# A hybrid decoder in one program: how the two FP4 feed-forward layers are entered

## The chip, the cores and the metric

The kernel runs on one core of a Trainium2 chip. The metric is the device time of one execution in microseconds (us), lower is better. A core has TensorE (PE, matrix products and transposes into the eight PSUM banks), VectorE (DVE), ScalarE (ACT), GpSimd (POOL) and SyncE (SP, which here only issues DMAs). Each works through its own instructions in the order in which they were written; between engines there are only semaphores.

## The reference, cut to what matters

Eight residual sublayers follow each other on x of 2 batches x 1024 tokens x 128 channels. Each takes the layer norm of x and adds its result to x:

```
x = x + attn_a(ln(x))   # 8 heads, causal, with decay and level weights, an output norm
x = x + ffn(ln(x))      # the "first layer" below
x = x + attn_b(ln(x))   # rotary softmax attention, 16 heads
x = x + ffn(ln(x))      # the same weights again: the "second layer"
x = x + ...             # linear attention, butterfly, two-point attention, butterfly

def ffn(x):             # w_gate, w_up: 352 x 128; w_down: 128 x 352
    gate, up = fp4_linear(x, w_gate), fp4_linear(x, w_up)
    return fp4_linear(silu(gate) * up, w_down)
def fp4_linear(x, w):   # both rounded to FP4 in blocks of 16 with a scale each
    return fp4(x) @ fp4(w).T
```

## The kernel before

The 2048 tokens are 16 tiles of 128, four tiles are a group. X holds x, XN its layer norm, XNT the transposed tokens (128 channels x 2048).

**First attention.** For each batch a folding stage (`prep`) makes 16 products of 1024 columns, two matmuls each, into three pairs of PSUM banks (0 to 5); ScalarE copies them out, in the second batch in turn with VectorE. Then come eight token tiles with eight heads each: scores, weights, transposes, values. The values of a tile add up in bank 6 or 7; VectorE normalises them, adds them to X and counts the tile in `x_ready[1]`.

**A feed-forward layer** (`ffn(f)`, f = 0 or 1) goes over eight pairs of tiles. For pair p, TensorE makes gate and up products into banks 0 to 3 (`gate_up`, L962); ScalarE takes Silu of the gates (L1504); VectorE multiplies by the ups (L2068) and rounds the hidden block to FP4 in eight more operations; GpSimd subtracts and scales (L2331, L2336, `quantise`); TensorE transposes that (L976) and multiplies it by the down weights (L988); VectorE adds the result to X. The work list of VectorE and GpSimd is `q_jobs`: hidden blocks ("h", p) and groups of tokens ("x", g). Groups 0 and 1 of the tokens are rounded early, during the attention ahead; groups 2 and 3 stand between the hidden blocks.

**How a layer is entered.** After the last values of the attention VectorE finishes the last tile, GpSimd takes the inverse deviations of the last group (`inverse_deviation`), ScalarE applies them (`layer_norm_finish`, L1370), copies the transposed first tokens from bank 4 to XNT (`evac_xt`, L1365) and, in the first layer, the transposed weights from banks 0 to 2 to WGUT and WDT (L1492 to L1495). Only then does the first `gate_up` run. TensorE transposes tokens (L950) and weights (L928, L931) directly behind the last values.

**Rotary attention and the second layer.** Maxima of the scores (L2126, VectorE), exponentials (L1567, ScalarE) and value products (L1097) run after a written list (`PLAN`). At its end ScalarE copies out the last sums (L1576), TensorE transposes them (L1117), VectorE divides; TensorE transposes two groups (L1124), ScalarE copies them (L1579), TensorE makes the output products (L1129), VectorE adds them to X (L2164) and takes statistics for two groups. GpSimd then makes two inverse deviations, ScalarE loads the Silu table (L1361) and norms both groups, the second behind the first Silu.

Of the kernel before, what the change touches and what calls it, by code (L numbers as in the profile page):

```python
# [21 lines left out]
P = 128  # L22
# [49 lines left out]
def build(nc, a, out, stop=8):  # L72
    ctx = ExitStack()
    with ctx:
# [127 lines left out]
        LG_BANK = [4, 5, 0, 1]  # L202
        GATE_SUMS_AT, GATE_ROWS_AT = 3, 4
# [260 lines left out]
        LAST_S1 = [e for e in PLAN if e[0] == "s1"][-1]  # L464

# [238 lines left out]
        def _(pe):  # L704
# [55 lines left out]

            def prep(b):
                for r, (kind, k) in enumerate(prep_items(b)):
                    n = b * NPREP + r
                    if n == GATE_SUMS_AT:
# [106 lines left out]
            def attend_small(b):  # L871
# [4 lines left out]
                for T in range(b * NI, b * NI + SMALL):  # L876
                    if T >= 2:
                        pe.wait_ge(x_ready[1], T - 1)
                    mm(bank(6 + T % 2, D), XNT[:, P * T:P * T + P], ident, start=True, stop=False, skip_group_check=True)
# [37 lines left out]

            def ffn(f):
# [3 lines left out]
                def weight_transposes():  # L922

                    pe.wait_ge(q_done, 2)
                    for c in range(6):
                        o = (c // 3) * BANK + (c % 3) * P
                        n = FCH[c % 3]
                        nc.tensor.transpose(PS[:, o:o + n], FWR[0:n, c, :], ident[0:n, 0:n])  # L928
                    for c in range(3):
                        n = FCH[c]  # L930
                        last = nc.tensor.transpose(PS[0:n, 2 * BANK + P * c:2 * BANK + P * c + P],  # L931
                                                   FWD[:, P * c:P * c + n], ident)
                    last.then_inc(ffw_psum, 1)
                    pe.wait_ge(ffw_ready, 3)

# [17 lines left out]
                def gate_up(p):  # L953
# [3 lines left out]
                    if n >= 1:  # L957
                        pe.wait_ge(h_ready, n)
                    for t in range(2):
# [63 lines left out]
            def rotary_attention():  # L1023
# [96 lines left out]

                pe.wait_ge(d_left, len(D_AT))
                for n, g in enumerate(range(NG // NB, NG)):
                    for t in range(GROUP):
                        last = nc.tensor.transpose(bank(n)[:, P * t:P * t + P], AO[:, GROUP * g + t, :], ident)  # L1124
                    last.then_inc(ao_psum, 1)
                for n in range(NG // NB):
                    pe.wait_ge(ao_ready, n + 1)
                    for t in range(GROUP):
                        last = mm(bank(6 + n)[:, P * t:P * t + P], AOT[:, n, P * t:P * t + P], BWO,  # L1129
                                  start=True, stop=True)  # L1130
                    last.then_inc(bo_psum, 1)
# [219 lines left out]
        def _(act):  # L1351
# [97 lines left out]

            for b in range(NB):  # L1450
                for r, (kind, k) in enumerate(prep_items(b)):
                    n = b * NPREP + r
                    if n == GATE_ROWS_AT:
# [29 lines left out]
            def ffn(f):  # L1483
# [3 lines left out]
                load_table(ACT.Silu)  # L1487
                layer_norm_finish(k_ln, NG - 1 if f == 0 else NG // NB)
                evac_xt(k_ln, 0, 4)
                if f == 0:  # L1490
                    act.wait_ge(ffw_psum, 1)
                    nc.scalar.copy(WGUT[:].rearrange("p (c n) -> p c n", c=2),  # L1492
                                   PS[:, 0:2 * BANK].rearrange("p (c n) -> p c n", c=2)[:, :, 0:FF]).then_inc(ffw_ready, 1)
                    nc.scalar.copy(WDT[:, 0:2, :].rearrange("p c n -> p (c n)"), bank(2, 2 * P)).then_inc(ffw_ready, 1)
                    nc.scalar.copy(WDT[0:FCH[2], 2, :], bank(2, 3 * P, FCH[2])[:, 2 * P:]).then_inc(ffw_ready, 1)  # L1495
                for p in range(NT // 2 + 2):
                    n = f * (NT // 2) + p
                    if p < NT // 2:
# [5 lines left out]
                        nc.scalar.activation(SG[p % 2], gates, ACT.Silu).then_inc(sg_ready, 1)  # L1504
                    if f == 0 and p == 0 and stop >= 6:
# [22 lines left out]
            def rotary_attention():  # L1528
# [19 lines left out]
                for e in PLAN:  # L1548
# [13 lines left out]
                    elif kind == "s2":  # L1562
# [4 lines left out]
                        nc.scalar.activation(PSLOT[n % NP], slot, ACT.Exp).then_inc(a_left, 1)  # L1567
                    elif kind == "aoT":
                        nc.scalar.copy(AOT0, slot[:, 0:BANK]).then_inc(a_left, 1)
                    elif kind == "pv" and e[2] == NI - 1:  # L1570
# [5 lines left out]
                        nc.scalar.copy(OS[:, c, :], bank(PV_BANK)).then_inc(os_ready, 1)  # L1576
                for n in range(NG // NB):
                    act.wait_ge(ao_psum, n + 1)
                    nc.scalar.copy(AOT[:, n, :], bank(n)).then_inc(ao_ready, 1)  # L1579
# [126 lines left out]
        def _(dve):  # L1706
# [324 lines left out]
            def ffn(f):  # L2031
# [23 lines left out]
                for kind, k in q_jobs(f):  # L2055
# [14 lines left out]
                    quantise(f, kind, k)  # L2070
                    if kind == "h" and k >= 2:
# [10 lines left out]
            def rotary_attention():  # L2082
# [78 lines left out]
                for n, g in enumerate(range(NG // NB, NG)):  # L2161
                    dve.wait_ge(bo_psum, n + 1)
                    xg = X[:, GROUP * g:GROUP * g + GROUP, :].rearrange("p t d -> p (t d)")
                    tt(xg, xg, bank(6 + n), ALU.add).then_inc(x_ready[3], GROUP)  # L2164
                    if stop > 3:
                        layer_norm_start(3, g)
# [140 lines left out]
        def _(pool):  # L2307
# [73 lines left out]
            for T in range(NT):  # L2381
# [8 lines left out]
                if stop > 1 and T - 1 in EARLY_X:  # L2390
                    quantise(0, "x", EARLY_X.index(T - 1))
# [6 lines left out]
            def ffn(f):  # L2398
# [4 lines left out]
                else:  # L2403
                    for k in range(NG // NB):
                        quantise(1, "x", k)
                    for g in range(NG // NB, NG):
                        inverse_deviation(3, g)
# [252 lines left out]
```

## Time and profile before

| what | value |
|---|---|
| median of 3 runs | 1173.93 us (1172.97 to 1176.37) |
| profiled execution, its own time | 1177.56 us |
| its span, first to last instruction | 1175.8 us |
| busy: TensorE, VectorE, ScalarE, GpSimd | 85%, 80%, 55%, 44% of the span |
| chain that ended last, by engine | TensorE 49%, VectorE 29%, issue 7%, GpSimd 5%, DMA 5%, ScalarE 4% |
| folding of the second batch | 237.8 to 265.4 us |
| first layer, from the last values to its end | 459.9 to about 550 us |
| second layer, from the last values to its end | 938.6 to about 1020 us |

Busy shares are means over stages with different limits, so what bounds an entrance is read from the timelines of its own stretch. A busy TensorE is not at its peak, since matmuls are pipelined. In the timelines a matmul of 32-bit floats counts as two instructions (x8 is four matmuls).

### The profile page before, as it was taken

Reading aid. Unit: us, or ns where it says so; the run is one execution under the profiler, and the core shown is the slowest. Engines: PE = TensorE matmul, PEld = TensorE weight load, DVE = VectorE, ACT = ScalarE, POOL = GpSimd, SP = SyncE. Lnnn points to the kernel's source line nnn. Section 1 sums busy time; section 2 is a strip of 40 time slices with the busy share of each in tenths; the row PEclk is TensorE's granted clock in tenths of the full one; section 3 lists DMA queues with packets and bytes.
Section 4 is the critical chain, followed back from the end, with each engine's and each line's share of the span. In section 5 each row is a group of like instructions: output and inputs, shape, how many; then the busy total and the mean of one; then the engine's idle time right before and its main releaser. Section 6 shows DMA issues by size and latency. Waiting matters only on the chain.

```text
span 1175.8 us, 19152 instructions
## 1 busy us (share of the span) xinstructions
PE 1003.6 (85%) x6123; PEld 587.5 (50%) x6123; DVE 945.9 (80%) x2455; ACT 645.9 (55%) x1083; POOL 512.0 (44%) x786
## 2 busy tenths in 40 slices
PE   6979999996888996667899999999999857688878
PEld 4467777745676875445322222232222235466756
DVE  5688997728999964799999999989999669777562
ACT  3644545423444553224378898878888822354343
POOL 1255444203545531354485565777352325504331
PEclk9999999997999999888589999999999979899979
DMA  6733222403332201000000001112110000000001
GB/s 183 250 138 117 72 71 72 178 38 121 110 112 89 72 1 55 13 1 1 1 1 1 1 2 36 55 37 73 37 37 20 1 25 1 1 1 2 1 0 37
DMA packets 50409, 60.57 MB, mean 52 GB/s; under 512 B 2154, under 2 KB 46098, under 8 KB 49812
## 3 DMA queue, kind: packets, MB, share of 16 engines
q1 hardware_dynamic: 50324, 59.51, 15.4%
q8 instruction: 44, 0.72, 0.3%
q14 instruction: 41, 0.34, 0.1%
HBM read 40.56 MB, written 18.94 MB: 51 GB/s over the span
## 4 chain that ended last, share of the span: by engine, by line
PE 49%; DVE 29%; issue 7%; POOL 5%; DMA 5%; ACT 4%; DVEq 0%; POOLq 0%; ACTq 0%
DVE BIG L2126 7%; PE PS L1097 7%; PE PS L1073 7%; PE PS L823 6%; PE PS L794 5%; PE PS L1083 3%; PE PS L813 3%; DMA MID<-skew 2%; PE PS L1273 2%; PE PS L782 2%; PE PS L785 2%; PE PS L1060 2%; DMA skew<-MID 2%; DVE MID L1849 2%; PE PS L1289 2%
## 5 line engine op out<-in xcount | busy, mean ns | idle before, releaser
L2126 DVE TENSOR_REDUCE BIG<-PS 128x1 f32<-128x512 f32 x512 | 319.1, 683 | 23.8 <-PE PS L1073 22.1
L1567 ACT ACTIVATE MID<-PS 128x1024 f32<-128x1024 f32 x193 | 192.0, 1026 | 37.1 <-PE PS L1083 35.5
L1073 PE MATMUL PS<-MID 64*128 64x512 bf16 x512 | 165.4, 404 | 7.5 <-DVE BIG L2126 3.5
L1083 PE MATMUL PS<-MID 64*128 64x512 bf16 x512 | 126.4, 388 | 2.8 <-ACT MID L1567 2.0
L1073 PEld LDWEIGHTS PS<-MID 64*128 64x128 bf16 x512 | 38.3, 94 | 172.3 <-DVE BIG L2126 148.7
L1097 PE MATMUL PS<-MID,BIG 128*32 128x512 f32 x772 | 114.6, 609 | 0.2
L2359 POOL TENSOR_TENSOR MID<-MID 128x256 f32<-128x256 f32 x64 | 49.7, 777 | 131.8 <-ACT MID L1414 131.8
L794 PE MATMUL PS<-BIG,XNT 128*128 (+4 forms) x256 | 101.2, 518 | 0.0
L823 PEld LDWEIGHTS PS<-BIG,MID 128*128 128x128 f32 x832 | 97.3, 192 | 6.4 <-issue 3.8
L823 PE MATMUL PS<-BIG,MID 128*128 (+1 forms) x832 | 98.1, 275 | 0.0
L962 PE MATMUL PS<-WGUT,XNT 128*128 128x352 f32 x128 | 55.6, 591 | 48.5 <-DVE MID L2068 34.4
L1411 ACT ACTIVATE MID<-BIG,GT 128x512 f32 (+7 forms) x64 | 56.7, 886 | 69.1 <-DVE MID L1864 68.9
L2372 POOL TENSOR_TENSOR MID<-MID 128x256 f32<-128x256 f32 (+1 forms) x64 | 45.1, 713 | 102.5 <-ACT MID L1440 75.3
L1428 ACT COPY MID<-PS 128x512 f32<-128x512 f32 (+3 forms) x128 | 58.1, 505 | 57.4 <-PE PS L813 57.3
L813 PE MATMUL PS<-CST,MID 128*128 128x128 f32 x416 | 57.0, 276 | 11.2 <-DVE MID L1896 10.4
L2331 POOL TENSOR_TENSOR MID<-MID 128x704 f32<-128x704 f32 (+1 forms) x20 | 31.9, 1594 | 77.6 <-DVE MID L1799 76.1
L962 PEld LDWEIGHTS PS<-WGUT,XNT 128*128 128x128 f32 x128 | 29.6, 243 | 67.5 <-issue 46.6
L1504 ACT ACTIVATE MID<-PS 128x704 f32<-128x704 f32 x16 | 12.1, 758 | 92.9 <-PE PS L962 92.9
L2544 POOL CAST BIG<-BIG 128x16 bf16<-128x16 f32 x16 | 4.1, 257 | 133.7 <-DVE BIG L2116 133.7
L794 PEld LDWEIGHTS PS<-BIG,XNT 128*128 128x128 f32 x256 | 44.2, 193 | 31.2 <-issue 31.2
L813 PEld LDWEIGHTS PS<-CST,MID 128*128 128x128 f32 x416 | 47.8, 142 | 21.4 <-issue 16.8
L2365 POOL TENSOR_TENSOR MID<-MID 128x128 f32<-128x128 f32 x128 | 56.6, 463 | 0.0
(324 smaller groups left out, 2266.0 us busy)
## 6 DMA issues: line engine op xcount, KB each, us to landing
skew<-MID SPq DMA_DIRECT2D x16, 1024.0 KB, 4.7
MID<-skew SPq DMA_DIRECT2D x16, 1024.0 KB, 5.4
BIG<-sums SPq DMA_DIRECT2D x2, 2048.0 KB, 11.9
MT<-in_L_ffn_up_weights SPq DMA_DIRECT2D x5, 512.0 KB, 3.7
NW<-in_L_ffn_down_weights SPq DMA_DIRECT2D x5, 512.0 KB, 3.7
BIG<-sums SPq DMA_DIRECT2D x4, 512.0 KB, 4.8
BIG<-sums SPq DMA_DIRECT2D x2, 1024.0 KB, 7.5
NW<-in_L_ffn_up_weights SPq DMA_DIRECT2D x4, 512.0 KB, 3.6
```

The costliest lines, as they stand in the source:

```text
L794: last = mm(PS[:, 1024 * k + c:1024 * k + c + w], XNT[:, P * T:P * T + P], KZ[:, bass.ds(2 * it + k, 1), c:c + w].rearrange("p o s -> p (o ...
L813: last = nc.tensor.transpose(bank(4 + bk)[:, P * jj:P * jj + P], A[:, k, P * j:P * j + P], ident)
L823: last = mm(bank(6 + T % 2, D), AT[:, k, P * j:P * j + P], V[:, j, bass.ds((2 * it + k) * D, D)], start=False, stop=False, skip_group_chec ...
L962: last = mm(bank(2 * c + t, FF), XNT[:, P * T:P * T + P], WGUT[:, FF * c:FF * c + FF], start=True, stop=True)
L1073: mm(d_bank(D_AT[e]), Q1T[u % 2][rows, h // 2, P * i:P * i + P], KT[u % 2][rows, h // 2, BANK * c:BANK * c + BANK], start=True, stop=True) ...
L1083: last = mm(slot[:, BANK * k:BANK * k + BANK], KT[u % 2][rows, r, P * j:P * j + P], Q2T[rows, r, BANK * c:BANK * c + BANK], start=True, st ...
L1097: last = mm(bank(PV_BANK)[32 * h:32 * h + 32, :], VG[:, u % 2, j, h, :], slot[:, BANK * (h % 2):BANK * (h % 2) + BANK], start=(j == 0), st ...
L1411: nc.scalar.activation(E[:, k, 0:P * i].rearrange("p (j s) -> p j s", j=i), GB[:, 0:i, bass.ds(h, 1), :].rearrange("p j o s -> p j (o s)") ...
L1428: nc.scalar.copy(AT[:, k, BANK * hf:BANK * hf + w], bank(4 + bk, w)).then_inc(tr_ev[bk], 1)
L1567: nc.scalar.activation(PSLOT[n % NP], slot, ACT.Exp).then_inc(a_left, 1)
L2126: nc.vector.reduce_max(MX[:, u % 2, i, h, c:c + 1], d_bank(n), AX.X).then_inc(d_left, 1)
L2365: ptt(E[:, k, s:s + P], E[:, k, s:s + P], WT[:, k, P * c:P * c + P], ALU.mult).then_inc(ew_ready, 1)
```

## The change

Weights and first tokens of the first layer are transposed in the folding stage of the second batch, at its items 4, 7, 10 and 13, through bank 6, and copied out there by ScalarE. For the first tokens, GpSimd rounds group 0 one tile earlier. So the first layer's `gate_up(0)` stands directly behind the last values; its Silu stands ahead of the norm of the last group. In the second layer the first tokens are transposed directly behind the last sums (`first_tokens`), `gate_up(0)` stands ahead of the output products (`output_products`), the Silu table is loaded behind the last exponential, VectorE does hidden block 0 ahead of the two residuals and their statistics, GpSimd finishes that block ahead of the two inverse deviations, and ScalarE norms both groups behind the first Silu. In the second layer's list token groups 2 and 3 stand behind hidden blocks 1 and 3 instead of 0 and 2. TensorE's line numbers shift: L950, L962 and L823 become L983, L997 and L853.

TensorE, folding of the second batch (MT and NW are the folded weights, MID holds the feed-forward weights). Before:

```order
L823 MATMUL PS<-BIG,MID 128x128 x16
L782 MATMUL PS<-XNT,MT 128x512 x16
L785 MATMUL PS<-NW,XNT 128x512 x16
L853 MATMUL PS<-BIG,XNT 128x128 x4
L879 MATMUL PS<-CST,XNT 128x128
```

And now:

```order
L812 MATMUL PS<-XNT,MT 128x512 x8
L785 MATMUL PS<-CST,MID 128x128 x2
L785 MATMUL PS<-CST,MID 128x96
L812 MATMUL PS<-XNT,MT 128x512 x6
L785 MATMUL PS<-CST,MID 128x128 x2
L785 MATMUL PS<-CST,MID 128x96
L812 MATMUL PS<-XNT,MT 128x512 x2
L815 MATMUL PS<-NW,XNT 128x512 x4
L782 MATMUL PS<-CST,MID 128x128 x2
L782 MATMUL PS<-CST,MID 96x128
L815 MATMUL PS<-NW,XNT 128x512 x6
L776 MATMUL PS<-CST,XN 128x128 x4
```

Thirteen transposes stand between the 32 folding products, and six products of 512 columns follow the last of them.

TensorE, from the last values to the first products of the first layer. Before:

```order
L823 MATMUL PS<-BIG,MID 128x128 x16
L950 MATMUL PS<-CST,XN 128x128 x4
L928 MATMUL PS<-CST,MID 128x128 x2
L928 MATMUL PS<-CST,MID 128x96
L931 MATMUL PS<-CST,MID 128x128 x2
L931 MATMUL PS<-CST,MID 96x128
L962 MATMUL PS<-WGUT,XNT 128x352 x4
L940 MATMUL PS<-CST,BIG 128x128 x4
```

And now:

```order
L853 MATMUL PS<-BIG,MID 128x128 x16
L997 MATMUL PS<-WGUT,XNT 128x352 x4
L973 MATMUL PS<-CST,BIG 128x128 x4
L997 MATMUL PS<-WGUT,XNT 128x352 x4
L983 MATMUL PS<-CST,XN 128x128 x4
```

The transposes are gone from here, and the butterfly's transposes (L940, now L973) stand right behind the first products.

ScalarE, from the last exponentials of rotary attention into the second layer. Before:

```order
L1567 ACTIVATE MID<-PS 128x1024 x7
L1576 COPY XNT<-PS 128x512
L1579 COPY XNT<-PS 128x512 x2
L1361 ACT_TABLE_LOAD
L1361 ACTIVATE unused<-CST 1x1
L1370 ACTIVATE XN<-X,nmr,rs_y 128x128 x4
L1365 COPY XNT<-PS 128x512
L1504 ACTIVATE MID<-PS 128x704
L1370 ACTIVATE XN<-X,nmr,rs_y 128x128 x4
L1504 ACTIVATE MID<-PS 128x704
```

And now:

```order
L1608 ACTIVATE MID<-PS 128x1024 x7
L1392 ACT_TABLE_LOAD
L1392 ACTIVATE unused<-CST 1x1
L1619 COPY XNT<-PS 128x512
L1396 COPY XNT<-PS 128x512
L1623 COPY XNT<-PS 128x512 x2
L1543 ACTIVATE MID<-PS 128x704
L1401 ACTIVATE XN<-X,nmr,rs_y 128x128 x8
L1543 ACTIVATE MID<-PS 128x704
```

The table load moves ahead of the copy of the last sums; all eight norms stand between the first and the second Silu.

The diff, cut to its core. The tables:

```diff
+        FFN_AT = {NPREP + 4: "gate", NPREP + 7: "up", NPREP + 10: "down", NPREP + 13: "tokens"}
...
-                if p % 2 == 0 and p // 2 + 2 < NG:
+                if p % 2 == f and p // 2 + 2 < NG:
                     jobs.append(("x", p // 2 + 2))
```

On TensorE:

```diff
+            def ffn_weights(what):
+                if what == "gate":
+                    pe.wait_ge(q_done, 2)
+                    pe.wait_ge(x_ready[1], NI - 1)
+                elif what == "tokens":
+                    pe.wait_ge(ffw_ready, 3)
+                    pe.wait_ge(q_done, q_index(0, "x", 0) + 1)
+                else:
+                    pe.wait_ge(ffw_ready, 1 if what == "up" else 2)
...
+            def first_tokens():
+                pe.wait_ge(q_done, q_index(1, "x", 0) + 1)
+                for t in range(GROUP):
+                    last = nc.tensor.transpose(bank(4)[:, P * t:P * t + P], XE[:, t, :], ident)
+                last.then_inc(xt_psum[3], 1)
...
                     if n >= 1:
                         pe.wait_ge(h_ready, n)
+                    else:
+                        pe.wait_ge(weighted, 2 + NT * H)
...
+                    if p < 2:
+                        pe.wait_ge(x_ready[k_ln], NT)
...
-                x_transposes(0)
-                if f == 0:
-                    weight_transposes()
                 for p in range(NT // 2 + 2):
                     if p < NT // 2:
                         gate_up(p)
+                    if f == 1 and p == 0:
+                        output_products()
                     if f == 0 and p == 0 and stop >= 6:
                         butterfly_columns()
```

On ScalarE:

```diff
+            def ffn_weights(what):
+                if what == "tokens":
+                    evac_xt(1, 0, 6)
+                    return
+                act.wait_ge(ffw_psum, 1 + ("gate", "up", "down").index(what))
+                if what == "gate":
+                    nc.scalar.copy(WGUT[:, 0:FF], bank(6, FF)).then_inc(ffw_ready, 1)
...
                         nc.scalar.activation(SG[p % 2], gates, ACT.Silu).then_inc(sg_ready, 1)
+                    if p == 0:
+                        layer_norm_finish(k_ln, NG - 1 if f == 0 else NG // NB)
...
+                        if e == LAST_S2:
+                            load_table(ACT.Silu)
```

On VectorE:

```diff
                     quantise(f, kind, k)
+                    if f == 1 and kind == "h" and k == 0:
+                        for n, g in enumerate(range(NG // NB, NG)):
+                            dve.wait_ge(bo_psum, n + 1)
...
+                            tt(xg, xg, bank(6 + n), ALU.add).then_inc(x_ready[3], GROUP)
+                            layer_norm_start(3, g)
```

On GpSimd:

```diff
-                if stop > 1 and T - 1 in EARLY_X:
-                    quantise(0, "x", EARLY_X.index(T - 1))
+                if T == EARLY_X[0]:
+                    quantise(0, "x", 0)
+                if T - 1 == EARLY_X[1]:
+                    quantise(0, "x", 1)
...
                     quantise(f, kind, k)
+                    if f == 1 and kind == "h" and k == 0:
+                        for g in range(NG // NB, NG):
+                            inverse_deviation(3, g)
```

## Rows read from the trace of the kernel before

**Rows 1.** VectorE's waits, first layer: line waited for, us, times, longest.

```profile
DVE MID L2068 <- ACT MID L1504: 10.6, 2, 10.3
```

**Rows 2.** The same view in the second layer.

```profile
DVE MID L2068 <- ACT MID L1504: 8.7, 2, 8.3
```

**Rows 3.** TensorE timeline, first layer: start, us, line, op, xcount, [idle <-releaser].

```profile
459.69 0.60 PE L950 MATMUL PS<-CST,XN 128*128 128x128 f32 x4
...
460.74 0.49 PE L931 MATMUL PS<-CST,MID 128*128 128x128 f32 x3
470.28 4.09 PE L962 MATMUL PS<-WGUT,XNT 128*128 128x352 f32 x8 [9.05 <-ACT WDT L1495]
...
476.30 2.60 PE L962 MATMUL PS<-WGUT,XNT 128*128 128x352 f32 x8 [1.50 <-DVE MID L2068]
```

**Rows 4.** VectorE timeline, start of the first layer.

```profile
464.57 0.38 DVE L1738 BATCH_NORM_AGGREGATE mv<-stats 128x2 f32<-128x6 f32 x4
475.26 0.89 DVE L2068 TENSOR_TENSOR MID<-MID,PS 128x704 f32<-128x704 f32 x1 [10.31 <-ACT MID L1504]
```

**Rows 5.** ScalarE timeline, start of the first layer.

```profile
467.04 1.65 ACT L1370 ACTIVATE XN<-X,nmr,rs_y 128x128 f32<-128x128 f32 x4 [8.52 <-POOL nmr L2323]
```

**Rows 6.** TensorE timeline, folding of the second batch.

```profile
237.79 13.90 PE L782 MATMUL PS<-XNT,MT 128*128 128x512 f32 x32
251.52 13.90 PE L785 MATMUL PS<-NW,XNT 128*128 128x512 f32 x32
```

**Rows 7.** That stretch, busy: PE, PEld, DVE, ACT, POOL; PEclk; DMA.

```profile
238.00:265.00 27.00, 27.00 (x64) 11.78 (x62) 8.57 (x7) 8.10 (x8) 0.00 (x0) 1.00 0.00 1
```

**Rows 8.** ScalarE timeline, end of rotary attention and start of the second layer.

```profile
938.65 0.59 ACT L1576 COPY XNT<-PS 128x512 f32<-128x512 f32 x1 [1.19 <-PE PS L1097]
...
942.46 1.28 ACT L1361 ACT_TABLE_LOAD   x1
943.76 0.20 ACT L1361 ACTIVATE unused<-CST 1x1 f32<-1x1 f32 x1
947.37 1.65 ACT L1370 ACTIVATE XN<-X,nmr,rs_y 128x128 f32<-128x128 f32 x4 [3.41 <-POOL nmr L2323]
...
954.63 0.76 ACT L1504 ACTIVATE MID<-PS 128x704 f32<-128x704 f32 x1 [5.15 <-PE PS L962]
```

**Rows 9.** TensorE timeline, first products of the second layer.

```profile
949.54 5.06 PE L962 MATMUL PS<-WGUT,XNT 128*128 128x352 f32 x8 [5.04 <-ACT XNT L1365]
```

**Rows 10.** VectorE timeline, start of the second layer.

```profile
943.28 0.69 DVE L2164 TENSOR_TENSOR X<-X,PS 128x512 f32<-128x512 f32 x1 [2.65 <-PE PS L1129]
...
946.80 0.38 DVE L1738 BATCH_NORM_AGGREGATE mv<-stats 128x2 f32<-128x6 f32 x4
955.50 0.89 DVE L2068 TENSOR_TENSOR MID<-MID,PS 128x704 f32<-128x704 f32 x1 [8.31 <-ACT MID L1504]
...
961.01 0.68 DVE L1785 TENSOR_REDUCE MID<-XN 128x32 f32<-128x512 f32 x1
...
966.42 0.88 DVE L2068 TENSOR_TENSOR MID<-MID,PS 128x704 f32<-128x704 f32 x1
...
973.00 0.89 DVE L2068 TENSOR_TENSOR MID<-MID,PS 128x704 f32<-128x704 f32 x1 [0.40 <-ACT MID L1504]
```

**Rows 11.** GpSimd timeline, start of the second layer.

```profile
945.38 0.23 POOL L2320 TENSOR_SCALAR var_eps<-mv 128x4 f32<-128x4 f32 x1 [13.01 <-DVE mv L1738]
...
961.18 1.67 POOL L2331 TENSOR_TENSOR MID<-MID 128x704 f32<-128x704 f32 x1 [11.80 <-DVE MID L1799]
962.92 1.39 POOL L2336 TENSOR_TENSOR MID<-MID 128x704 f32<-128x704 f32 x1
```

**Rows 12.** SyncE's DMA issues behind the last values.

```profile
468.62 0.33 SPq L675 DMA_DIRECT2D NW<-in_L_ffn_up_weights  x1
```

**Rows 13.** Maxima L2126 in two rotary stretches: DVE busy, PEclk, DMA.

```profile
580.00:600.00 20.00, 17.86 (x30) 0.51 0.00 0
600.00:620.00 20.00, 19.25 (x32) 1.00 0.00 1
```

More of the change, by code:

```diff
@@ L464, in build @@
         LAST_S1 = [e for e in PLAN if e[0] == "s1"][-1]
+        LAST_S2 = [e for e in PLAN if e[0] == "s2"][-1]
         def d_bank(n):
@@ L759, in gate_rows @@
                 nc.tensor.transpose(bank(6, P), GT[:], ident).then_inc(gr_psum, 1)
+            def ffn_weights(what):
[9 more added lines that the diff above has]
+                    for t in range(GROUP):
+                        last = nc.tensor.transpose(bank(6)[:, P * t:P * t + P], XN[:, t, :], ident)
+                    last.then_inc(xt_psum[1], 1)
+                    return
+                for c in range(3):
+                    n = FCH[c]
+                    if what == "down":
+                        last = nc.tensor.transpose(PS[0:n, 6 * BANK + P * c:6 * BANK + P * c + P],
+                                                   FWD[:, P * c:P * c + n], ident)
+                    else:
+                        last = nc.tensor.transpose(bank(6)[:, P * c:P * c + n],
+                                                   FWR[0:n, 3 * (what == "up") + c, :], ident[0:n, 0:n])
+                last.then_inc(ffw_psum, 1)
             def prep(b):
@@ L763, in prep @@
                     n = b * NPREP + r
+                    if n in FFN_AT:
+                        ffn_weights(FFN_AT[n])
                     if n == GATE_SUMS_AT:
@@ L916, in project, with output_products @@
                 mm(bank(qk_bank(T), 2 * D), XNT[:, P * T:P * T + P], BWQ, start=True, stop=True).then_inc(qk_psum, 1)
+            def first_tokens():
+                pe.wait_ge(q_done, q_index(1, "x", 0) + 1)
+                for t in range(GROUP):
+                    last = nc.tensor.transpose(bank(4)[:, P * t:P * t + P], XE[:, t, :], ident)
+                last.then_inc(xt_psum[3], 1)
+            def output_products():
+                for n in range(NG // NB):
+                    pe.wait_ge(ao_ready, n + 1)
+                    for t in range(GROUP):
+                        last = mm(bank(6 + n)[:, P * t:P * t + P], AOT[:, n, P * t:P * t + P], BWO,
+                                  start=True, stop=True)
+                    last.then_inc(bo_psum, 1)
             def ffn(f):
@@ L921, in ffn @@
                 k_ln = 1 + 2 * f
[L922 to L934, printed above, removed]
                 def butterfly_columns():
@@ L1123, in rotary_attention @@
                     for t in range(GROUP):
-                        last = nc.tensor.transpose(bank(n)[:, P * t:P * t + P], AO[:, GROUP * g + t, :], ident)
+                        last = nc.tensor.transpose(bank((5, 7)[n])[:, P * t:P * t + P], AO[:, GROUP * g + t, :], ident)
                     last.then_inc(ao_psum, 1)
[L1126 to L1131, printed above, removed]
             rotary_attention()
@@ L1448, in small_evac @@
                 nc.scalar.copy(quarter(AT, h)[:, 0:w], bank(4 + bk, w)).then_inc(tr_ev[bk], 1)
+            def ffn_weights(what):
+                if what == "tokens":
+                    evac_xt(1, 0, 6)
+                    return
+                act.wait_ge(ffw_psum, 1 + ("gate", "up", "down").index(what))
+                if what == "gate":
+                    nc.scalar.copy(WGUT[:, 0:FF], bank(6, FF)).then_inc(ffw_ready, 1)
+                elif what == "up":
+                    nc.scalar.copy(WGUT[:, FF:2 * FF], bank(6, FF)).then_inc(ffw_ready, 1)
+                else:
+                    nc.scalar.copy(WDT[:, 0:2, :].rearrange("p c n -> p (c n)"), bank(6, 2 * P))
+                    nc.scalar.copy(WDT[0:FCH[2], 2, :], bank(6, 3 * P, FCH[2])[:, 2 * P:]).then_inc(ffw_ready, 1)
             for b in range(NB):
@@ L1452, in _ @@
                     n = b * NPREP + r
+                    if n in FFN_AT:
+                        ffn_weights(FFN_AT[n])
                     if n == GATE_ROWS_AT:
@@ L1567, in rotary_attention @@
                         nc.scalar.activation(PSLOT[n % NP], slot, ACT.Exp).then_inc(a_left, 1)
+                        if e == LAST_S2:
+                            load_table(ACT.Silu)
                     elif kind == "aoT":
@@ L1576, in rotary_attention @@
                         nc.scalar.copy(OS[:, c, :], bank(PV_BANK)).then_inc(os_ready, 1)
+                evac_xt(3, 0, 4)
                 for n in range(NG // NB):
                     act.wait_ge(ao_psum, n + 1)
-                    nc.scalar.copy(AOT[:, n, :], bank(n)).then_inc(ao_ready, 1)
+                    nc.scalar.copy(AOT[:, n, :], bank((5, 7)[n])).then_inc(ao_ready, 1)
             rotary_attention()
@@ L2160, in rotary_attention @@
                            NREC[:, c].unsqueeze(3).broadcast_to([P, GROUP, HG, DH]), ALU.mult).then_inc(d_left, 1)
[L2161 to L2166, printed above, removed]
             rotary_attention()
```

15 lines of the change are left out of this document (5 added, 10 removed).

## The prediction

> **What bounds the kernel now.** First I read VectorE's waits in the two feed-forward layers: in each there are two waits, nearly all of it one long wait of the first hidden block for the Silu, 10.3 and 8.3 us [rows 1, 2]. Behind it VectorE never idles for more than 0.4 us [rows 10], so both layers are bound by VectorE, and what an earlier entrance can win is at most that wait, and only if VectorE's next work is also there in time.
>
> Then the chain into the first layer. VectorE ends the last tile's norm and statistics at 464.95 (464.57 + 0.38) [rows 4], ScalarE norms the last group from 467.04, waiting for GpSimd [rows 5], and the first products start at 470.28, waiting for the last weight copy [rows 3]; the first hidden block starts at 475.26 [rows 4]. But these products take group 0, which was ready long before. TensorE itself is free once its last values end, at 459.69.
>
> The second layer's entrance has the same shape: output products, residuals from 943.28 to 947.18 (946.80 + 0.38), norm at 947.37, products at 949.54, hidden block at 955.50 [rows 8 to 10].
>
> **Folding stage (cost).** TensorE is busy 27.00 of 27.00 us there [rows 7], 64 instructions back to back from 237.79 [rows 6], and the next attention needs all of it. So nothing hides the thirteen transposes. In their old place the same thirteen run from 459.69 to 461.23 (460.74 + 0.49), 1.54 us [rows 3]: I take **+1.5 us**. Upper end +3.1, if each of the four pieces also shows a hand-over of 0.40, the small wait in rows 10; the lower end is +1.5, as a saturated engine cannot take them in for nothing. Between pieces lie two or three items, and ScalarE, busy 8.10 of 27.00 us, has room for five copies that are smaller than those that it makes there. GpSimd does nothing in these 27 us [rows 7] and so hides the end of the earlier rounding of group 0. Its start lies beside VectorE's work on the tile ahead and could hold that up by no more than its two operations, 3.06 us for a larger block [rows 11]. I cost it at nothing, since TensorE goes from that tile's values into the folding without a wait [rows 6]; 3.1 is the upper end if that cover is gone.
>
> **First layer (gain).** The first products now start at 459.7 to 459.9. Warm they take 2.60 us [rows 3], then the Silu 0.76 [rows 8]: 463.3. At the low clock they take 4.09 [rows 3]: 464.8. VectorE comes free only at 464.95, so its own finish of the last tile is what is late next, and the first hidden block starts at about 465.05 instead of 475.26: **-10.2 us**. The products' clock doesn't enter; a product time of 5.06 as in rows 9 would cost 0.7. The norm of the last group, now behind the Silu, still ends at 468.7 (467.04 + 1.65) and is first read by token group 3, several blocks later.
>
> What is queued behind: TensorE waits at the butterfly's transposes for a load of 256 KB that SyncE issues only after the last values. The load behind it has landed when the one after that goes out, at 468.62 [rows 12], and I take ours as in by then. Then 0.6 of transposes, 4.09 of `gate_up(1)` cold, 0.76 of Silu: 474.1. VectorE needs it after hidden block 0 and token group 2, which take 10.92 (955.50 to 966.42) [rows 10], so at 465.05 + 10.92 = 475.97. It is covered by about 1.9 us; a load later than 470.5 would show.
>
> **Second layer.** Four steps.
> (1) The table load, 1.28 and 0.20 behind it, together 1.50 [rows 8], now follows the last exponential, which ends at 937.46 (938.65 less the wait of 1.19) and stands ahead of the copy of the last sums: 938.98 instead of 938.65, +0.33.
> (2) VectorE's divide ended at 940.63 (943.28 less 2.65) [rows 10], now 940.96. Eight transposes at 0.12 (1.54 / 13) bring 941.9, warm products 2.60, Silu 0.76 and hand-over 0.1: hidden block 0 at 945.35 instead of 955.50. TensorE is busy here up to that point, so I take the warm time; with 5.06 [rows 9] it is 2.5 later.
> (3) Block 0 takes 5.51 (955.50 to 961.01), the two residuals with statistics 3.90 [rows 10]: VectorE is done at 954.8. But block 1 needs the second Silu, and ScalarE has all eight norms ahead of it. Those wait for GpSimd, which now finishes block 0 first: 950.86 + 0.1 + 3.13 (961.18 to 962.92, + 1.39) = 954.1; then two inverse deviations at 1.99 (945.38 to 947.37) [rows 8, 11]: 958.1; norm 1.65, Silu 0.76, hand-over 0.1: block 1 at 960.6. VectorE idles 5.8 us. The wait has moved from ahead of block 0 to ahead of block 1.
> (4) Before, block 1 started at 966.42 behind token group 2, and block 2 at 973.00 [rows 10]. Now block 1 (5.51, without GpSimd beside it) and group 2 (5.41) bring block 2 at 971.5. From there both lists hold the same work. Gain 1.5; with 0.1 off for the hand-overs **-1.4 us**. Ends: +1.1 (products cold throughout) and -6.3 (below).
>
> A page speaks against step (1). Rows 8 show the load ending and its dummy activation beginning at once, 1.50 us in all. The Trainium skill, ScalarE: Activation LUTs, section What ACT_TABLE_LOAD costs, counts a drain of about 1380 ns to each switch, 2.66 us in total; here the trace doesn't show it, and with it the sum would be some 1.2 us higher.
>
> **Sum.** +1.5 - 10.2 - 1.4 = -10.1 us. The profiled execution takes 1177.56, so 1167.5 by its own time; it lies 3.63 above the median of 1173.93. The same step from the median gives **1163.8 us**. A measurement tells about 0.3% from no change, 3.5 us, so faster means under 1170.4.
>
> **Rivals.**
> - *The second layer wins its full entrance.* If the second Silu isn't held by the norms (they come sooner than GpSimd's times say), VectorE goes from the residuals straight to block 1: 10.15 less 3.90 is -6.3 instead of -1.4, so 1158.9. Against it: ScalarE's new order, L1543 behind eight norms. Chance 0.08.
> - *The butterfly's weights hold the first layer.* TensorE takes everything in order, so a late load holds back `gate_up(1)` and with it block 1. If it takes half as long again as the bound above (468.62 less 459.9, 8.7, and 4.4 more), it lands at 473.0, 2.5 past the point from which it shows: 1166.3. Against it: it was issued ahead of a load that had landed by 468.62 [rows 12]. Chance 0.06.
> - *The clock in rotary attention.* From 580 to 600 TensorE had 0.51 of its clock, hence 1.2 GHz nearly throughout, and 30 maxima got done; from 600 to 620 it had 1.00, hence 2.4 GHz, and 32 [rows 13]. So 20 us at the low level cost 2 maxima of 0.6, 1.2 us. If the clock rises elsewhere when all comes earlier, by up to 40 us, 2.5 us are won or lost: 1161.3 or 1166.3. Nothing in the profile says which. Chance 0.08.
> - *The table load costs twice its row.* Were ScalarE to stand idle behind the load for another 1.28, the copy of the last sums would come that much later: 1165.1. Against it: the dummy activation at 943.76 [rows 8]. Chance 0.02.
> - *Slower: the folding stage loses its clock.* It runs 27 us at clock 1.00 [rows 7]. If the four interruptions took TensorE to half, each us of that stretch would cost another; from 10.1 of its 27 us on the change is slower, and with all of them it would end at 1191. For it: four new waits for other engines. Against: rows 3 show transposes at full speed, and each wait is for something done items before. Chance 0.04, of it 0.03 slower.
> - *The entrance doesn't move*, since `gate_up(0)` waits for something that the trace doesn't show: first-layer gain zero, 1174.0. Chance 0.02.
>
> **How the numbers follow.** The forecast has 0.70, with a range of its own of 1161.5 to 1167 from its terms (at the top half of what the folding and the second layer can add, 1.6 + 3.1 + 2.5; at the bottom 2.3 for the clock). The rivals hold 0.08, 0.06, 0.08, 0.02, 0.04 and 0.02. The range 1159.0 to 1168.5 leaves out most of the first rival, of the slower one and of the last, and a tenth of the forecast. Faster: 0.70 + 0.08 + 0.06 + 0.08 + 0.02 = 0.94; within 0.3%: 0.01 + 0.02 = 0.03; slower 0.03.
>
> **What would show it.** Folding from its first to its last product 1.5 us longer. First products of the first layer starting with the end of the last values, VectorE without a wait ahead of block 0. In the second layer hidden block 0 some 10 us nearer to the last values, then one wait of 5 to 6 us ahead of block 1, ended by a Silu that stands behind eight norms. Wrong would be a first layer whose wait reappears ahead of its block 1, or a second layer without that new wait.

## The result and the profile after

The change makes the kernel **faster by 0.58%**: 1168.20 us (median of 20 executions, 1163.44 to 1173.82) against 1175.66 (1171.25 to 1179.06) for the kernel before beside it, ratio **0.9942 [0.9928, 0.9955]**, 7.5 us. The forecast was a gain of 10.1 us, a ratio of 1163.8 / 1173.93 = 0.9914. Two later comparisons of the same two kernels gave 0.9938 [0.9916, 0.9960] and 0.9934 [0.9916, 0.9953]. The profiled execution took 1167.74 us (before: 1177.56), with a span of 1165.9.

VectorE's waits in the first layer, and below them in the second (line waited for, us in total, times, longest):

```profile
DVE MID L2112 <- ACT MID L1543: 1.6, 2, 1.0
...
DVE MID L2112 <- ACT MID L1543: 10.3, 2, 5.9
```

In the first layer the wait of 10.3 us [rows 1] is gone. In the second the total has even grown against 8.7 [rows 2], as there is now a wait of 4.41 us ahead of block 0 and one of 5.89 ahead of block 1.

TensorE's timeline in the folding of the second batch and at the start of the first layer (start, us, line, operation, [idle and what ended it]):

```profile
234.91 7.03 PE L812 MATMUL PS<-XNT,MT 128*128 128x512 f32 x16
241.78 0.47 PE L785 MATMUL PS<-CST,MID 128*128 128x128 f32 x3
242.08 5.34 PE L812 MATMUL PS<-XNT,MT 128*128 128x512 f32 x12
...
258.22 0.60 PE L776 MATMUL PS<-CST,XN 128*128 128x128 f32 x4
258.65 5.32 PE L815 MATMUL PS<-NW,XNT 128*128 128x512 f32 x12
265.38 1.13 PE L883 MATMUL PS<-BIG,XNT 128*128 128x128 f32 x8 [1.41 <-DVE BIG L2012]
...
459.18 2.53 PE L997 MATMUL PS<-WGUT,XNT 128*128 128x352 f32 x8
466.26 0.66 PE L973 MATMUL PS<-CST,BIG 128*128 128x128 f32 x4 [4.54 <-DMA BIG<-in_L_ffn_W_con]
466.75 4.22 PE L997 MATMUL PS<-WGUT,XNT 128*128 128x352 f32 x8
```

No wait stands between the folding's pieces [rows 6 for before]; from its first product to the next scores it takes 30.47 us (265.38 less 234.91). The first products (L997) stand directly behind the last values and take 2.53, at the higher clock (1.00, 2.4 GHz). TensorE does wait 4.54 us for the butterfly's weights, as W_con lands at about 466.2.

VectorE's timeline at the start of both layers:

```profile
464.07 0.38 DVE L1782 BATCH_NORM_AGGREGATE mv<-stats 128x2 f32<-128x6 f32 x4
464.36 0.85 DVE L2112 TENSOR_TENSOR MID<-MID,PS 128x704 f32<-128x704 f32 x1
475.27 0.88 DVE L2112 TENSOR_TENSOR MID<-MID,PS 128x704 f32<-128x704 f32 x1
...
932.96 0.89 DVE L2112 TENSOR_TENSOR MID<-MID,PS 128x704 f32<-128x704 f32 x1 [4.41 <-ACT MID L1543]
938.47 0.68 DVE L2119 TENSOR_TENSOR X<-X,PS 128x512 f32<-128x512 f32 x1
...
948.26 0.89 DVE L2112 TENSOR_TENSOR MID<-MID,PS 128x704 f32<-128x704 f32 x1 [5.89 <-ACT MID L1543]
959.20 0.88 DVE L2112 TENSOR_TENSOR MID<-MID,PS 128x704 f32<-128x704 f32 x1
```

Block 0 of the first layer follows the last statistics without a wait, and block 1 (475.27) has none either: the late W_con is covered. In the second layer block 1 waits 5.89 us, where before it waited for nothing [rows 10]. ScalarE's timeline shows for what:

```profile
918.57 6.60 ACT L1608 ACTIVATE MID<-PS 128x1024 f32<-128x1024 f32 x7 [0.29 <-PE PS L1119]
925.19 1.28 ACT L1392 ACT_TABLE_LOAD   x1
926.48 0.20 ACT L1392 ACTIVATE unused<-CST 1x1 f32<-1x1 f32 x1
926.59 0.56 ACT L1619 COPY XNT<-PS 128x512 f32<-128x512 f32 x1
...
943.84 1.65 ACT L1401 ACTIVATE XN<-X,nmr,rs_y 128x128 f32<-128x128 f32 x4 [10.99 <-POOL nmr L2367]
945.87 1.65 ACT L1401 ACTIVATE XN<-X,nmr,rs_y 128x128 f32<-128x128 f32 x4 [0.39 <-POOL nmr L2367]
947.42 0.73 ACT L1543 ACTIVATE MID<-PS 128x704 f32<-128x704 f32 x1
```

The second Silu (947.42) stands behind the eight norms, which wait 10.99 us for GpSimd.

The same landmarks in all profiles of the two kernels, each time the difference of two starts or ends in one trace (two profiles before, three after, in each row in the order in which they were taken; "last values" is VectorE's first statistic on the last tile):

| stretch | before | after |
|---|---|---|
| start to first folding product (only GpSimd's rounding of group 0 moved) | 237.8, 234.8 | 234.9, 232.8, 237.4 |
| folding to the first scores | 29.04, 29.04 | 30.47, 30.47, 30.48 |
| first scores to last values (the same) | 193.1, 195.3 | 194.0, 195.1, 192.9 |
| last values to block 0, first layer | 15.37, 15.85 | 4.98, 4.98, 4.98 |
| block 0 to the end of the last exponential | 462.2, 462.8 | 460.8, 461.7, 462.2 |
| last exponential to block 2, second layer | 35.54, 35.44 | 34.03, 34.05, 34.02 |
| block 2 to block 7 | 39.30, 39.36 | 39.45, 39.47, 39.54 |
| block 7 to the end of the span | 163.5, 163.4 | 167.3, 163.4, 165.2 |

The three edited stretches agree within 0.5 us between profiles. The others differ by up to 5. The last one was forecast to stay as it is; the first profile after has it 3.75 us longer (167.25 against 163.50).

### The profile page after: what moved, and what is told of

Same layout as the page of the kernel before. It is cut to its first block and busy times, and to the rows that moved or that the text cites. A ratio compares the mean times of both kernels' runs of the same rounds, so it can differ in the third digit from the quotient of the medians.

```text
span 1165.9 us, 19160 instructions
## 1 busy us (share of the span) xinstructions
PE 1003.1 (86%) x6123; PEld 589.1 (51%) x6123; DVE 941.7 (81%) x2455; ACT 646.4 (55%) x1084; POOL 512.5 (44%) x786
## 5 line engine op out<-in xcount | busy, mean ns | idle before, releaser
L1109 PE MATMUL PS<-MID 64*128 64x512 bf16 x512 | 165.2, 404 | 7.0 <-DVE BIG L2176 2.9
L853 PEld LDWEIGHTS PS<-BIG,MID 128*128 128x128 f32 x832 | 97.3, 192 | 6.4 <-issue 3.8
L853 PE MATMUL PS<-BIG,MID 128*128 (+1 forms) x832 | 98.1, 275 | 0.0
L997 PE MATMUL PS<-WGUT,XNT 128*128 128x352 f32 x128 | 53.2, 571 | 37.9 <-DVE MID L2112 37.7
L997 PEld LDWEIGHTS PS<-WGUT,XNT 128*128 128x128 f32 x128 | 28.8, 237 | 54.6 <-issue 35.3
```

The source lines that it names most:

```text
L853: last = mm(bank(6 + T % 2, D), AT[:, k, P * j:P * j + P], V[:, j, bass.ds((2 * it + k) * D, D)], start=False, stop=False, skip_group_chec ...
L997: last = mm(bank(2 * c + t, FF), XNT[:, P * T:P * T + P], WGUT[:, FF * c:FF * c + FF], start=True, stop=True)
L1109: mm(d_bank(D_AT[e]), Q1T[u % 2][rows, h // 2, P * i:P * i + P], KT[u % 2][rows, h // 2, BANK * c:BANK * c + BANK], start=True, stop=True) ...
```

## The experiments

Three theories came up. **A**: all terms of the forecast hold, and the gain that is missing is TensorE's clock in stretches that the edit doesn't touch, which differs from run to run. **B**: one part of the change costs something in every run. **C**, formed after the first four runs: the second layer's part leads the kernel into the linear attention at 1.2 GHz more often, and loses there what its entrance wins.

**1. The change once more** (no edit).

> The changed kernel once more, for a second trace. Theory A (every term of the sum holds, and what is missing to it lies in TensorE's clock in stretches that the change doesn't edit): folding 27.5 us plus 1.4, first hidden block 5.2 us behind the last values, second layer's wait of 5.9 us ahead of block 1, all as in the first trace; but the slow stretches of rotary attention and at the entrance of linear attention end elsewhere, and the span moves with them by 2 to 4 us. Theory B (a part of the change costs something behind its own place, every time): the same stretches are slow again by the same amounts, above all the 3.8 us at the entrance of linear attention.

Measured 0.9938 [0.9916, 0.9960]. Its profile has the same edited stretches, but 163.35 us behind block 7 where the first profile has 167.25. So these 3.75 us don't come in every run.

**2. The first layer and the folding alone.** The second layer's part undone, at its core:

```diff
-                    if f == 1 and p == 0:
-                        output_products()
...
+                if f == 1:
+                    layer_norm_finish(3, NG // NB)
+                    evac_xt(3, 0, 4)
...
-                        if e == LAST_S2:
-                            load_table(ACT.Silu)
```

> Only the first layer's part of the change: transposes in the folding stage, earlier rounding of group 0, first products directly behind the last values; the second layer is entered as before. Theory A: -10.4 in the layer and +1.4 in the folding stage, -9.0 us, ratio 0.992. Theory B, if the loss hangs on this part: -6 us, ratio 0.995. The edits can't give more than -10.4.

Measured 0.9940 [0.9920, 0.9961], and in a second comparison on another occasion:

> The first layer's part and the folding alone, once more, for a second profile and more times. Theory C (the second layer's part loses at the linear attention's entrance what its own entrance wins): 0.9925 to 0.994, no more than 0.001 from the whole change; the 20 us behind the last block's product not at 1.2 GHz throughout, and 163.4 us from there to the end. Theory A: the same times, but the clock there may be either.

0.9920 [0.9907, 0.9933]. The forecast of this part, +1.5 - 10.2 = -8.7 us, is a ratio of 0.9926 and lies between the two (7.1 and 9.4 us), nearer to theory A's 0.992 than to B's 0.995. C's guess of its clock was wrong: the second profile shows 1.2 GHz behind the last block and 165.3 us from there to the end.

**3. The second layer's part alone.** The first layer's part and the folding undone:

```diff
-                    if n in FFN_AT:
-                        ffn_weights(FFN_AT[n])
...
+                if f == 0:
+                    x_transposes(0)
+                    weight_transposes()
```

> Only the second layer's part: first tokens behind the last sums, first products ahead of the output products, residuals behind hidden block 0; the first layer is entered as before. Theory A: -1.5 us, ratio 0.9987, hardly to be told from no change. Theory B, if the loss hangs on this part: +1 to +2.5 us, ratio 1.001 to 1.002, with linear attention entered at the low clock.

Measured 1.0005 [0.9987, 1.0023], and once more:

> The second layer's part alone, once more. Theory C: 1.000 to 1.001 again, as 1.5 us won between the last exponential and block 2 and 1.8 us lost behind the last block; the profile again shows 1.2 GHz for about 20 us behind the last block and 165 us or more from there to the end. Theory A (the edit's 1.5 us are kept, the first comparison was chance): 0.9987, and the clock there may be either.

1.0016 [1.0003, 1.0029]. From the last exponential to block 2 the two profiles take 34.05 and 34.03 us, so the entrance wins its 1.5 us each time; yet the time isn't shorter (+0.6 and +1.9 us). The first interval still holds theory A's 0.9987, the second doesn't: here a term is lost. Again the clock wasn't in each profile as C had it: 165.1 us behind block 7 in the first, 163.7 in the second. The second is a profile of an execution of 1171.31 us, the fastest of its ten, and so shows little of what the usual one loses.

**4. The change, third time**, beside the two halves:

> The changed kernel once more, beside the two halves on the same chip. Theory C: 0.993 to 0.9945, and again the lower clock for 20 us behind the last block with 165 us or more from there to the end, in most profiles. Theory A: 0.992 to 0.9935, about 0.0013 below the first layer's part alone.

0.9934 [0.9916, 0.9953], inside the range of either theory, and 165.2 us behind block 7, as C had it. In the same comparison the first layer's part alone stands at 0.9920: the whole change is not below it by 0.0013, as A expected, but 0.0014 above, with intervals that overlap.

**5. The norms behind the second Silu.** This tests step (3) of the forecast's second layer: that the new wait is owed to ScalarE's order.

```diff
-                    if p == 0:
-                        layer_norm_finish(k_ln, NG - 1 if f == 0 else NG // NB)
+                    if f == 0 and p == 0:
+                        layer_norm_finish(1, NG - 1)
...
-                    if f == 1 and p == 0:
+                    if f == 1 and p == 1:
+                        layer_norm_finish(3, NG // NB)
                         layer_norm_finish(3, NG - 1)
```

> The changed kernel with ScalarE's eight norms of the second layer moved from ahead of the second Silu to behind it and behind the copy of token group 1. If the new wait of 5.9 us ahead of hidden block 1 is owed to that order, it goes: the second Silu is ready long before VectorE ends the residuals, and the span is 5 to 5.9 us shorter than the changed kernel's, ratio to the kernel before 0.989 to 0.990. If GpSimd's inverse deviations or the first products hold block 1 anyway, nothing changes: 0.994.

Measured **0.9876 [0.9851, 0.9901]**, 1161.81 us: 7.3 us below the change's 0.9938 on the same chip by the ratios, 5.6 by the medians. VectorE's timeline of this kernel, blocks 0 to 2 and the residuals between:

```profile
937.30 0.89 DVE L2113 TENSOR_TENSOR MID<-MID,PS 128x704 f32<-128x704 f32 x1 [4.41 <-ACT MID L1543]
942.82 0.68 DVE L2120 TENSOR_TENSOR X<-X,PS 128x512 f32<-128x512 f32 x1
944.74 0.66 DVE L2120 TENSOR_TENSOR X<-X,PS 128x512 f32<-128x512 f32 x1
946.63 0.85 DVE L2113 TENSOR_TENSOR MID<-MID,PS 128x704 f32<-128x704 f32 x1
957.54 0.88 DVE L2113 TENSOR_TENSOR MID<-MID,PS 128x704 f32<-128x704 f32 x1
```

Block 1 follows the residuals without a wait. From the last exponential to block 2 it is 28.01 us instead of 34.03, 6.0 us. So the wait was owed to ScalarE's order. The ratio lies below the expected 0.989 to 0.990, which its interval holds.

**6. Products that fill TensorE's gaps ahead of the linear attention.** In front of the last two blocks' transposes of the second layer TensorE has gaps of 2.3 and 2.6 us; six and seven products whose result nobody reads go there:

```diff
+                    if f == 1 and p >= NT // 2:
+                        pe.wait_ge(h_ready, NT)
+                        for k in range(p - 2):
+                            mm(bank(0, FF), ident, WGUT[:, 0:FF], start=True, stop=True)
                     if p >= 2:
                         hidden_transposes(p - 2)
```

The rows that led there are the stretches of 4 us behind block 7 (busy time of TensorE, weight loads, VectorE, ScalarE and GpSimd; then the granted clock, DMA share, GB/s). In the first profile after:

```profile
998.65:1002.65 4.00, 1.60 (x13) 1.16 (x11) 3.86 (x7) 1.30 (x5) 2.90 (x2) 1.00 0.00 0
1002.65:1006.65 4.00, 2.90 (x12) 2.64 (x12) 3.83 (x11) 0.65 (x4) 1.33 (x1) 0.54 0.01 2
1006.65:1010.65 4.00, 2.01 (x8) 1.60 (x9) 0.55 (x5) 1.10 (x5) 3.43 (x6) 0.50 0.00 0
1010.65:1014.65 4.00, 3.32 (x16) 2.84 (x14) 1.40 (x7) 3.01 (x6) 0.00 (x0) 0.50 0.00 0
1014.65:1018.65 4.00, 2.65 (x12) 2.06 (x11) 1.54 (x9) 1.80 (x5) 2.13 (x5) 0.50 0.00 0
1018.65:1022.65 4.00, 3.32 (x10) 2.24 (x11) 0.00 (x0) 1.17 (x2) 0.00 (x0) 0.50 0.00 0
```

The same from block 7 on in the kernel with the first layer's part alone, from the second stretch to the fifth:

```profile
1004.93:1008.93 4.00, 1.57 (x12) 1.41 (x12) 3.83 (x11) 0.65 (x4) 1.33 (x1) 1.00 0.01 2
1008.93:1012.93 4.00, 2.01 (x10) 1.62 (x11) 0.55 (x5) 1.19 (x5) 3.43 (x6) 0.78 0.00 0
1012.93:1016.93 4.00, 2.65 (x15) 2.25 (x14) 1.67 (x9) 3.60 (x7) 0.12 (x1) 0.79 0.00 0
1016.93:1020.93 4.00, 2.61 (x19) 2.12 (x20) 1.27 (x5) 1.72 (x6) 2.00 (x5) 1.00 0.00 0
```

At 1.2 GHz throughout (0.50) the last block's transposes, the linear attention's transposes of weights and tokens and its first products, which follow each other through ScalarE's copies, run one behind the other at half speed. VectorE's wait for these products shows it, in the kernel before and in the first profile after:

```profile
1033.26 0.69 DVE L2194 TENSOR_SCALAR BIG<-PS 128x512 f32<-128x512 f32 x1 [1.70 <-PE PS L1173]
1023.24 0.69 DVE L2238 TENSOR_SCALAR BIG<-PS 128x512 f32<-128x512 f32 x1 [4.97 <-PE PS L1204]
```

That is 3.3 of the 3.75 us; the other 0.5 come ahead of the last residual. Of the profiles without filling products, four of six with the second layer's part have four or more such stretches at 0.50 to 0.56 and 165.1 to 167.3 us to the end, and one of four without it (165.3); the others take 163.3 to 163.7. These ten profiles are too few to show that the second layer's part makes the difference.

> The changed kernel, with 6 and 7 products of no use (identity by gate weights, 352 columns, into the free bank 0) in the two gaps that TensorE has in front of the last two blocks' transposes of the second feed-forward layer. They fill 2.3 and 2.6 us of idle time. Theory C (the second layer's part lets the linear attention start at 1.2 GHz in most runs, as in three of four profiles with that part, where the stretch from the last block's product to the end took 165.1 to 167.3 us, against 163.4 to 163.5 without): the granted clock stays at 1.00 in the 20 us behind the last block, that stretch takes 163.5 us or less, and the time falls by 2 to 3 us against the change, to a ratio of 0.991 to 0.992 of before. Theory A (the clock differs from run to run, whatever the edit): 0.993 to 0.995, as without them.

> The kernel before, with the same products of no use in the same two gaps. Theory C: nothing to win there, since before starts the linear attention mostly at the higher level: 0.999 to 1.001. Theory A: the same as what the changed kernel wins by them, so the ratio of the two kernels with them stays at 0.994.

> The changed kernel with the second groups of normalisations behind the second Silu of the second layer (0.9876 in the last comparison), and the same products of no use in the two gaps. Theory C: 2 to 3 us less than without them, 0.985 to 0.986, as its profile too held 1.2 GHz behind the last block for 20 us. Theory A: 0.987 to 0.988.

> The second layer's part alone with the products of no use in the two gaps (before with them: 1.0007). Theory C (what that part lost was TensorE's clock behind the last block): the clock there stays at 1.00, about 164 us from the last block's product to the end as in the two other kernels with them and a changed second layer, and the 1.5 us of its entrance come through: 0.999 to 0.9998. A cost somewhere else, not seen in the profiles' rows: 1.001 to 1.0025, the sum of 1.0010 and 0.0007.

| kernel | as it is | with filling products |
|---|---|---|
| before | 1 | 1.0007 [0.9993, 1.0020] |
| second layer's part alone | 1.0005 [0.9987, 1.0023], 1.0016 [1.0003, 1.0029] | **0.9975 [0.9959, 0.9992]** |
| the change | 0.9942, 0.9938, 0.9934 (intervals above) | 0.9932 [0.9916, 0.9947] |
| norms behind the second Silu | 0.9876 [0.9851, 0.9901] | 0.9872 [0.9852, 0.9893] |

In the second layer's part alone with filling products, the second to the fifth stretch behind block 7 read:

```profile
1014.51:1018.51 4.00, 3.56 (x24) 2.86 (x23) 3.83 (x11) 0.97 (x4) 1.33 (x1) 1.00 0.01 2
...
1022.51:1026.51 4.00, 2.43 (x19) 1.83 (x16) 1.58 (x9) 3.97 (x11) 0.00 (x0) 1.00 0.00 0
1026.51:1030.51 4.00, 2.07 (x15) 1.60 (x16) 1.35 (x7) 2.19 (x7) 2.12 (x5) 1.00 0.00 0
```

The clock stays at 1.00, and 161.8 us lead from block 7 to the end. This half of the change, which was worth nothing or less, now wins 2.9 us. That speaks against the alternative, a cost that no row shows, which would have left 1.001 to 1.0025; but it is more than the 1.5 us of the entrance and more than C expected (0.999 to 0.9998). The whole change and the kernel of experiment 5 don't follow C either: with the clock at the entrance at 1.00 as well, they come to 0.9932 and 0.9872, where A expected 0.993 to 0.995 and 0.987 to 0.988.

The traces show two reasons why the filled kernels can't be read as a plain test of C. The first is that there is a second place behind block 7 whose time goes with the clock. Some 111 to 116 us behind the start of block 7 TensorE makes four products of 256 columns for two-point attention, between transposes and copies. In the second profile of the change they run at 1.2 GHz (0.50), in the third at 2.4 GHz (1.00):

```profile
1109.58 3.78 PE L1345 MATMUL PS<-BIG,XNT 128*128 128x256 f32 x8 [0.68 <-ACT XNT L1396]
1116.03 1.99 PE L1345 MATMUL PS<-BIG,XNT 128*128 128x256 f32 x8 [0.67 <-ACT XNT L1396]
```

So the stretch behind block 7 has two parts, which come out fast or slow by themselves:

| profiles | block 7 to the first butterfly's first residual | from there to the end |
|---|---|---|
| before, two | 77.9, 77.8 | 85.6, 85.6 |
| first layer's part alone, two | 77.8, 81.9 | 85.6, 83.4 |
| second layer's part alone, two | 81.8, 78.2 | 83.3, 85.6 |
| the change, three | 81.6, 77.8, 81.8 | 85.7, 85.6, 83.4 |
| norms behind the second Silu | 81.9 | 83.5 |
| with products: before; second layer's part; the change; norms behind | 80.9; 78.4; 78.3; 78.4 | 83.3; 83.4; 85.6; 85.6 |

Without filling products a slow entrance costs 3.7 to 4.1 us, and in four of the five profiles with one some 2.2 come back in the second place. The second layer's part with filling products is fast in both: its 161.8 us lie 2.1 below the 163.9 of the two other changed kernels with them, all of it in the second place, where nothing was edited or filled.

The second reason is that in the kernel before the products didn't hold the clock. It stays at 1.00 for four stretches and falls in the next two, just where the linear attention begins:

```profile
1027.10:1031.10 4.00, 2.79 (x14) 2.12 (x14) 1.36 (x7) 1.70 (x6) 2.13 (x5) 0.65 0.00 0
1031.10:1035.10 4.00, 3.32 (x8) 1.91 (x8) 0.34 (x1) 1.17 (x2) 0.00 (x0) 0.50 0.00 0
```

Its entrance took 80.9 us instead of 77.8 or 77.9. So its 1.0007 doesn't show what the products alone cost or win. What is left: a slow entrance costs an execution 3.7 us or more, and the second layer's part alone gained by the products, in part at least through the second place. That this part brings the low clock about, and how much of the missing gain of the whole is due to it, stays open.

**7. The kernel before, a second profile.**

> The kernel before once more, for a second profile. Theory C: the stretch from the last block's product to the end takes 163.0 to 164.0 us as in its first profile, and the clock behind the last block is mostly above 0.7. Theory A: it may as well take 165 to 167.

163.4 us behind block 7, as in its first profile; it is the second value before in each row of the table of stretches.

## Why the prediction was right and where it was wrong

**Folding, +1.5: right.** 30.47 against 29.04 us, +1.43 in every profile, at a clock of 1.00 as in [rows 7]. The rival in which the folding loses its clock didn't come. The hand-overs cost nothing, and the earlier rounding by GpSimd neither, since no wait stands ahead of the folding.

**First layer, -10.2: right.** Last values to block 0 went from 15.37 to 4.98 us, -10.4. What came late next was VectorE's own finish of the last tile, as forecast, and the load of W_con stayed covered: it landed at about 466.2, some 7 us behind the start of the first products, where the forecast took it as in by 468.62. That rival didn't come.

**Second layer, the entrance: right in each row.** From the end of the last exponential (at 925.17), block 0 came after 7.79 us (forecast 945.35 - 937.46 = 7.89), block 1 after 23.09 (23.14) and block 2 after 34.03 (34.04). The new wait of 5.8 us measured 5.89, for the reason given, so the rival in which the second layer wins its full entrance didn't come; experiment 5 makes it come. The table load delays the copy of the last sums to 1.42 us behind the last exponential instead of 1.19, +0.23 (forecast +0.33). The Trainium skill, ScalarE: Activation LUTs, section What ACT_TABLE_LOAD costs, adds a drain of about 1380 ns to a switch; the copy at 926.59 stands 1.40 us behind the load's start, so the trace doesn't show one here either.

**Second layer, its worth of -1.4: wrong, and this is the step that failed.** The forecast said of block 2 "From there both lists hold the same work." and from that took the gain as kept to the end, with no term for what comes behind block 7. The work up to block 7 takes the same time (39.30 against 39.45 us from block 2), but the stretch behind it doesn't: 163.3 to 167.3 us by TensorE's clock at the linear attention's entrance (3.7 to 4.1 us) and in two-point attention (2.2). Alone this part measured +0.6 and +1.9 us instead of -1.4. With their mean of +1.2 for -1.4 the sum is -8.7 + 1.2 = -7.5 us, what was measured; since each half is known to some 2 us only, so close an agreement is luck. Why this part loses its gain is shown in part: the traces show the price of the low clock, but not that this part brings it about more often.

**The clock as a rival.** The forecast had one such rival, in the rotary attention, with 0.08 and 2.5 us either way. The mechanism is the one seen in the traces, the place is not: from block 0 to the last exponential the changed kernel was even a little faster (460.8 to 462.2 us against 462.2 to 462.8). A price for the clock belonged on the stages behind the second layer, which the forecast took as untouched. The executions' mean granted clocks go with their times: of 33 executions of the changed kernel, the 12 with a mean below 0.9375 took 1170.9 us on average, the other 21 took 1166.7. In the kernel before, 12 of 67 lie below, and these take no longer (1175.9 against 1176.0). This is a correlation, and a mean doesn't tell where the clock was low: the first profile after, with the longest stretch behind block 7, has 0.940 and belongs to the 21.

**The base.** The three executions shown before had a median of 1173.93; the series of 20 that holds them and the four later ones gave 1174.73 to 1176.71. So the absolute time of 1163.8 was some 2 us too low from the start, and the ratio is the fairer comparison: 0.9914 forecast, 0.9942 [0.9928, 0.9955] measured.

## What to carry to other kernels

A shorter way into a stage counts only as far as the next engine's order lets it: ask which instruction stands ahead of the second piece of work, not only of the first; here eight norms ahead of one Silu held back 6 us, and moving them won them (0.9876 instead of 0.9938). Price a stretch behind the edit, too, if TensorE runs there in short pieces that wait for copies: the same program took 163.4 or 167.3 us there in two executions, as the granted clock had it. Test the halves of a change apart, since the whole (0.9942) hid that one half was worth nothing. And see in the control's own trace whether it held what it was to hold: here it lost the clock 16 us on.

## What the runs showed of the hardware

The granted clock behind the last block differs between executions of one and the same program: 0.50 for some 20 us in the first profile after, 0.69 to 0.88 and then 1.00 in the second, 3.9 us apart (167.25 and 163.35). The Trainium skill, TensorE: Matmul & The Clock Gate, Part 1, calls the number of products at the lower clock variable from run to run in one kernel; the traces agree. The cost falls on short pieces that wait for each other: VectorE's wait for the linear attention's products is 4.97 us instead of 1.70, and one set of products of two-point attention takes 3.78 us instead of 1.99.

The stretch up to the first folding product took 237.8 and 234.8 us in two profiles of one program, the kernel before. A difference of two single profiles of this kernel below some 5 us therefore says nothing until it is broken into stretches.

Filling products can cost as well as win. In the kernel before they gave 1.0007 [0.9993, 1.0020], the clock fell all the same, only later, and the stretch behind block 7 grew from 163.5 to 164.2 us. In the change the entrance took 78.3 us with them, where its own profile at the fast entrance took 77.8: they run 3.82 and 4.31 us in gaps of 2.3 and 2.6.
